# Reordering the attention steps of a state-space, attention and experts kernel by a table of begin times

## The chip, the cores and the metric

The kernel runs on one core of a Trainium2 chip. Times are device microseconds of one execution of the whole program. The core has five engines that each take their instructions in order and wait for one another through semaphores: TensorE (PE), VectorE (DVE), ScalarE (ACT), GpSimd (POOL) and SyncE (SP), which here issues all DMA transfers.

## The reference

```python
h = _L0_tok_ref(x, ...)                       # 3 state-space layers: (64, 750, 64) -> (64, 187, 64)
h = h + _L0_attn_ref(_layernorm(h), ...)      # the stage that is changed
h = h + _L0_ffn_ref(_layernorm(h), ...)       # 16 experts, top 2

# _L0_attn_ref, for 64 sequences of t = 187 rows and d = 64, h = 4 heads of 16:
x = (inputs - mu) * rsqrt(var + 1e-05) * ln_gamma + ln_beta        # a second normalisation
q, k, v = split_heads(x @ Wq.T + bq), split_heads(x @ Wk.T + bk), split_heads(x @ Wv.T + bv)
pos = (rel @ Wpos.T + bpos).reshape(t, t, h, hd)      # rel: encodings of the distance, clipped at 30
scores = ((q + u_bias) k + (q + v_bias) pos) / sqrt(hd)
attn = softmax(scores)
return (attn v).reshape(b, t, d) @ Wo.T + bo
```

## The kernel before

Three stages follow each other, each in a block of its own: `state_space_layers`, `attention`, `experts`. Attention handles one sequence of 187 rows at a time, as two halves of 96 partitions (96 and 91 rows). Its work is split into seven chains of steps, the lists of `ATTENTION`, numbered 0 to 6:

- 0: load (SP).
- 1: two normalisations, the layer norm outside and the one inside. Each is features (the sum, L970), centre (L974), square (L977), squares (L980) and variance (L983) on VectorE, root on GpSimd (a power of -0.5 of 96 x 2 numbers, L1256) and scale on VectorE (L987). The first leaves `xc`, the second `xn`. Then turn (a transpose on TensorE, L1290) and affine (ScalarE, L1129).
- 2: q (TensorE, L1298), q_out (ScalarE, L1136), rel (TensorE, L1305), rel_out (ScalarE, L1145), fill, kv (TensorE, L1311 and L1314), kv_out (VectorE, L1200 and L1201). All its products go through one PSUM bank, `ps_q`. fill is four GpSimd operations (L1265) that spread the clipped edges over `rel_sc`.
- 3: store_rel writes `rel_sc` to the DRAM tensor `spread` (L1083), load_pos reads it back skewed as `pos` (L1099), with the residual rows (L1100). There is one `spread` for all sequences.
- 4: two qk steps (TensorE, L1324), add (VectorE, `ps_s` in PSUM and `pos`, L1209), top (the maximum, L1215), shift (L1220), and four exp steps, one a head, on ScalarE (L1156).
- 5: inverse (L1226) and divide (L1232) on VectorE, four times probs (transposes on TensorE, L1332) and probs_out (ScalarE, L1163), context (TensorE, L1341), context_out (ScalarE, L1169), w_o (TensorE, L1348) and sum (VectorE, L1239).
- 6: store (SP).

In round i, chain k handles sequence i - k, so seven sequences are under way; buffers are rings of four. There are 64 rounds and six more. Each engine walks through its own steps of a round in one common order. `chains_order` sorts all steps by their begin, which is the sum of the extents (third number of a step) ahead of it in its chain; ties go by chain, then step.

Within a chain a step waits until the step ahead of it in the list is done, because a chain counts its finished steps in one semaphore (`normal_done`, `project_done`, `skew_done`, `score_done`, `output_done`). The first step of a chain waits in the same way for the last step of the chain for the sequence before; q, for instance, waits for the last step of chain 2 of the sequence ahead. A step that needs another chain waits for all of it (`count_through`): qk for chain 2, add for chain 3, inverse for chain 4.

By the begins before, VectorE's order in a round is features, inverse, divide, centre, square, squares, variance, scale, the second normalisation, add, top, kv_out, shift, sum. TensorE's is q, qk, probs, rel, qk, probs, turn, probs, kv, probs, context, w_o. ScalarE's ends with the fourth probs_out, exp, exp, context_out, exp, exp. GpSimd's is root, root, fill. SP's is load, store_rel, store, load_pos.

`EXPERT` is ordered by the same function; its steps are not changed.

Of the kernel before, what the change touches and what calls it, by code (L numbers as in the profile page):

```python
# [282 lines left out]
def state_space_layers(nc, ctx, x, weights, u_rows, scratch, hidden):  # L283
# [459 lines left out]
    def _(pe):  # L743
# [112 lines left out]
        def iteration(i):  # L856
            for what in iteration_plan(i):
# [16 lines left out]
HEADS, HEAD = 4, 16  # L874
# [11 lines left out]
LN_EPS = 1e-5  # L886


NORMALISE = [("features", 1, 0.3), ("centre", 1, 0.3), ("square", 1, 0.3), ("squares", 1, 0.3),
             ("variance", 1, 0.2), ("root", 1, 0.9), ("scale", 1, 0.3)]  # L890

ATTENTION = [
    [("load", 32, 2.3)],
    NORMALISE + NORMALISE + [("turn", 1, 0.8), ("affine", 1, 0.5)],
    [("q", 1, 1.5), ("q_out", 1, 0.9), ("rel", 1, 0.9), ("rel_out", 1, 0.9), ("fill", 1, 2.5), ("kv", 1, 1.3),
     ("kv_out", 1, 0.8)],
    [("store_rel", 32, 3.0), ("load_pos", 64, 3.0)],  # L900
    [(("qk", c), 1, 2.6) for c in range(2)] + [("add", 1, 1.7), ("top", 1, 1.7), ("shift", 1, 0.2)]
    + [(("exp", h), 1, 0.9) for h in range(HEADS)],
    [("inverse", 1, 0.2), ("divide", 1, 1.8)]
    + [((what, c, half), 1, 0.8) for c in range(2) for half in range(2) for what in ("probs", "probs_out")]
    + [("context", 1, 1.3), ("context_out", 1, 0.4), ("w_o", 1, 0.5), ("sum", 1, 0.3)],
    [("store", 32, 2.3)]]
RANKING = ("best", "equal", "rank", "lowest", "mark", "without")
EXPERT = [
    [("load", 32, 2.3)],
    NORMALISE + [("turn", 1, 0.9), ("turned", 1, 0.7)],  # L910
    [("logits", 1, 0.4), ("logits_out", 1, 0.3)]
# [4 lines left out]
    [("front", 0, 2.4)] + [(("pair", p), 2, 1.8) for p in range(EXPERTS // 2)],  # L916
    [("moe_out", 1, 0.6), ("turn_back", 1, 0.9), ("begin", 1, 0.4)]
    + NORMALISE + [("gamma", 1, 0.4), ("beta", 1, 0.4), ("sum", 1, 0.4)],
    [("store", 32, 2.3)]]


def chain_length(chain):
# [4 lines left out]
def count_before(chains, k, n, piece):  # L927

    return piece * chain_length(chains[k]) + sum(weight for _, weight, _ in chains[k][:n])
# [6 lines left out]

def chains_order(chains):

    begins = [(sum(extent for _, _, extent in chain[:n]), k, n) for k, chain in enumerate(chains)
              for n in range(len(chain))]  # L940
    return [(k, n) for _, k, n in sorted(begins)]


def walk(eng, chains, pieces, do):


    order = chains_order(chains)

    def iteration(i, place, j=None):
        for k, n in order:  # L950
            if not isinstance(i, int) or 0 <= i - k < pieces:
                turn = i // RING if isinstance(i, int) else j
                turn, at = turn + (place - k) // RING, (place - k) % RING
                do(k, n, chains[k][n][0], i - k, at, turn)

    full = -(-(len(chains) - 1 + RING) // RING)
    for i in range(full * RING):
        iteration(i, i % RING)
    with eng.Fori(full, pieces // RING) as j:
        for place in range(RING):  # L960
            iteration(j * RING + place, place, j)
    for i in range(pieces, pieces + len(chains) - 1):
        iteration(i, i % RING)


def normalise_step(dve, name, before, done, x, xc, square, total):

    wide = total[:, :, None].to_broadcast(list(x.shape))
    if name == "features":
        dve.tensor_reduce(total, x, mybir.AxisListType.X, ALU.add).then_inc(done, 1)  # L970
    elif name == "centre":

        dve.wait_ge(done, before)
        dve.scalar_tensor_tensor(xc, wide, -1.0 / E, x, ALU.mult, ALU.add).then_inc(done, 1)  # L974
    elif name == "square":
        dve.wait_ge(done, before)
        dve.tensor_tensor(square, xc, xc, ALU.mult).then_inc(done, 1)  # L977
    elif name == "squares":
        dve.wait_ge(done, before)
        dve.tensor_reduce(total, square, mybir.AxisListType.X, ALU.add).then_inc(done, 1)  # L980
    elif name == "variance":
        dve.wait_ge(done, before)
        dve.tensor_scalar(total, total, 1.0 / E, LN_EPS, ALU.mult, ALU.add).then_inc(done, 1)  # L983
    elif name == "scale":

        dve.wait_ge(done, before)
        dve.tensor_tensor(xc, xc, wide, ALU.mult).then_inc(done, 1)  # L987


def attention(nc, ctx, weights, hidden, spread, attended):  # L990
# [184 lines left out]
    def _(dve):  # L1175
# [5 lines left out]
        def do(k, n, name, b, place, turn):  # L1181
            before = count_before(chains, k, n, b)
            if k == 1:
# [8 lines left out]

                frm, to = (hx[:, place, :, :], xc[:, :, :]) if n < len(NORMALISE) else (xc[:, :, :], xn[:, :, :])
                normalise_step(dve, name, before, normal_done, frm, to, square[:, :, :], root[:, :])
# [160 lines left out]
def experts(nc, ctx, weights, attended, out):  # L1355
# [7 lines left out]
    def sem(name):  # L1363
        return ctx.enter_context(nc.semaphore(name))
# [52 lines left out]
    stored = [sem(f"stored_ffn{p}") for p in range(RING)]  # L1417
    chains = EXPERT
    blocks = BATCH * TOKENS // BLOCK
# [91 lines left out]
    def _(dve):  # L1511
# [4 lines left out]
        def do(k, n, name, blk, place, turn):  # L1516
            before = count_before(chains, k, n, blk)
            if k == 1 and n < len(NORMALISE):
                if n == 0:
# [79 lines left out]
            elif name == "begin":  # L1599
# [3 lines left out]
                   .then_inc(finish_done, 1)  # L1603
            elif k == 4 and first_of_finish <= n < first_of_finish + len(NORMALISE):
                dve.wait_ge(finish_done, before)
# [243 lines left out]
```

## Time and profile before

| | us |
|---|---|
| median of 3 runs | 9146.24 |
| lowest and highest | 9144.89, 9170.36 |
| profiled execution: its time | 9156.03 |
| profiled execution: its span | 9154.0 |
| first and last attention step on VectorE after the set-up begin at | 7112.5, 8237.6 |

The page of the profile gives, over the whole span: TensorE busy 74%, VectorE 79%, ScalarE 60%, GpSimd 67%. These are means over three stages with different limits. All times of the trace count from the start of the span. A timeline row tells when an operation began, how long it lasted, and in brackets how long its engine had been idle before it and who ended that; rows of a TensorE step can hold several instructions, whose lengths overlap with the next step's.

### The profile page before, as it was taken

The page shows a single profiled execution, that of the slowest core. Times are in us where ns is not written, and L with a number is a line of the kernel's source. Part 1 is how long each engine was busy: PE and PEld are TensorE (multiplying, and loading weights), DVE is VectorE, ACT ScalarE, POOL GpSimd, SP SyncE. Part 2 cuts the span into 40 slices and gives each one's busy share as a digit, 9 for nine tenths or more (in the row PEclk, how much of TensorE's full clock was granted, in tenths as well). Part 3 has the DMA queues.
Part 4 walks back from the last instruction along what each step waited for, and adds up shares of the span by engine and source line. Part 5 has one row for each costly group of instructions (what it writes and reads, how often), then busy time and mean ns, then how long its engine had stood idle before and what let it go on. Part 6 is the DMA issues. An engine that isn't in the chain of part 4 may idle for free. (4 is left out here: it accounts for less than half of the span.)

```text
span 9154.0 us, 129302 instructions
## 1 busy us (share of the span) xinstructions
PE 6795.5 (74%) x43074; PEld 2728.4 (30%) x43074; DVE 7222.4 (79%) x7063; ACT 5481.0 (60%) x11302; POOL 6174.1 (67%) x4103
## 2 busy tenths in 40 slices
PE   5777777777777777777777777777776677777888
PEld 1222222222222222222222222222222454443333
DVE  5888888888888888888888898888895555555555
ACT  4566666666666666666666666666664344443333
POOL 4788888888888888888888888888884222220000
PEclk8678777777777777777777787777775555558989
DMA  5778888878888888777788888888784333330000
GB/s 165 237 259 266 269 265 265 264 258 270 267 266 263 265 264 270 253 264 263 261 270 268 266 272 264 271 264 267 263 274 151 86 94 93 90 83 15 8 7 7
DMA packets 979162, 1937.61 MB, mean 212 GB/s; under 512 B 583752, under 2 KB 666701, under 8 KB 978589
## 3 DMA queue, kind: packets, MB, share of 16 engines
q1 hardware_dynamic: 978589, 1930.46, 65.0%
q8 instruction: 300, 4.92, 0.2%
q14 instruction: 273, 2.24, 0.1%
HBM read 1459.34 MB, written 438.45 MB: 207 GB/s over the span
## 5 line engine op out<-in xcount | busy, mean ns | idle before, releaser
L690 DVE TENSOR_TENSOR_SCAN h<-ps_d,b_x 128x750 f32<-128x750 f32 (+1 forms) x3584 | 5905.7, 1702 | 853.0 <-ACT ps_d L597 374.6
L597 ACT ACTIVATE ps_d<-ps_d,decay 128x750 f32<-128x750 f32 (+2 forms) x6144 | 3479.2, 621 | 2049.9 <-PE ps_d L821 2029.7
L727 POOL TENSOR_TENSOR b_x<-b_x,b_in 128x750 f32<-128x750 f32 x2048 | 3291.0, 1648 | 657.9 <-DMA b_x<-u_rows 482.0
L821 PE MATMUL ps_d<-stack,pick 96*128 96x238 bf16 (+6 forms) x9728 | 2175.0, 337 | 1233.3 <-DVE h L690 1161.8
L730 POOL TENSOR_TENSOR b_x<-b_x,b_in 128x750 f32<-128x750 f32 (+1 forms) x1536 | 2473.3, 1642 | 620.2 <-DMA b_x<-u_rows 619.1
L850 PE MATMUL ps_y<-h,c_out 128*32 128x256 f32 x21504 | 2050.0, 470 | 547.3 <-DVE h L690 327.6
L821 PEld LDWEIGHTS ps_d<-stack,pick 96*128 96x128 bf16 x9728 | 744.6, 105 | 2945.4 <-DVE h L690 1936.4
L615 ACT ACTIVATE y_sb<-ps_y 128x512 f32<-128x512 f32 (+1 forms) x1408 | 827.0, 587 | 224.3 <-PE ps_y L850 213.1
L850 PEld LDWEIGHTS ps_y<-h,c_out 128*32 128x32 f32 x21504 | 503.0, 121 | 1428.0 <-ACT y_sb L615 525.9
L1256 POOL TENSOR_TENSOR root<-root,power 96x2 f32<-96x2 f32 x128 | 89.3, 697 | 757.0 <-DVE root L983 757.0
L1634 POOL TENSOR_TENSOR root_ffn<-root_ffn,power_ffn 125x3 f32<-125x3 f32 x32 | 27.2, 849 | 708.6 <-DVE root_ffn L983 708.6
L1597 DVE TENSOR_TENSOR weighted<-ps_m,active 128x375 f32<-128x375 f32 x512 | 257.5, 545 | 301.9 <-ACT active L1479 300.3
L1163 ACT ACTIVATE probsT<-ps_t 96x384 f32<-96x384 f32 (+1 forms) x256 | 124.3, 486 | 413.8 <-PE ps_t L1332 413.8
L1479 ACT ACTIVATE active<-ps_h,b 128x375 f32<-128x375 f32 x512 | 261.4, 567 | 101.5 <-PE ps_h L1652 100.7
L1332 PE MATMUL ps_t<-ident_att,scores 96*96 96x96 f32 (+1 forms) x1024 | 219.7, 367 | 56.2 <-DVE scores L1232 51.6
L1659 PE MATMUL ps_m<-mix_parts,select 112*128 112x375 bf16 x512 | 158.5, 345 | 137.9 <-DVE weighted L1597 121.4
L1652 PE MATMUL ps_h<-xT_ffn,w 64*128 64x375 f32 x1024 | 252.0, 570 | 0.0
L1265 POOL TENSOR_TENSOR rel_sc<-rel_sc,nothing 96x260 f32<-96x260 f32 (+3 forms) x256 | 230.8, 929 | 13.5 <-ACT rel_sc L1145 13.4
L1689 PE MATMUL ps_o<-weighted,w 128*64 128x375 f32 x1024 | 232.8, 535 | 0.6 <-DVE weighted L1597 0.6
L1156 ACT ACTIVATE scores<-scores,top 96x187 f32<-96x187 f32 x512 | 224.8, 441 | 9.0 <-DVE top L1220 4.8
L769 PEld LDWEIGHTS ps_r<-halver,y_nat 64*128 64x128 f32 (+2 forms) x1152 | 190.6, 243 | 92.5 <-issue 61.9
L769 PE MATMUL ps_r<-halver,y_nat 64*128 64x32 f32 (+2 forms) x1152 | 213.2, 327 | 0.3
(158 smaller groups left out, 5666.7 us busy)
## 6 DMA issues: line engine op xcount, KB each, us to landing
b_x<-u_rows SPq DMA_DIRECT2D x1536, 750.0 KB, 5.7
y_scratch<-y_sb SPq DMA_DIRECT2D x384, 768.0 KB, 7.1
b_x<-u_rows SPq DMA_DIRECT2D x256, 748.0 KB, 5.9
spread<-rel_sc SPq DMA_DIRECT2D x128, 423.0 KB
y_scratch<-y_sb SPq DMA_DIRECT2D x128, 384.0 KB, 4.9
pos<-spread SPq DMA_DIRECT2D x128, 280.5 KB
stack<-part SPq DMA_DIRECT2D x96, 187.5 KB, 5.6
y_nat<-y_scratch SPq DMA_DIRECT2D x1024, 12.0 KB, 4.0
```

The source lines that it names most:

```text
L597: last = act.activation(d, d, ACT.Exp, scale=decay[:, stage, e:e + 1])
L615: act.activation(to, ps_y[:, 0:256 * segs], ACT.Copy).then_inc(y_copied, 1)
L690: dve.tensor_tensor_scan(h[:, g % 2, place * wide:(place + 1) * wide], ps_d[:, d_slot(stage, s), 0:wide], b_x[:, slot, half:half + wide], ...
L727: last = pool.tensor_tensor(b_u, b_u, b_in[0][:, 0:n], ALU.mult)
L730: last = pool.tensor_tensor(b_u, b_u, b_in[stage][:, None, 0:n].to_broadcast([128, f, n]), ALU.mult)
L769: last = pe.matmul(ps_r[:, a:a + rows // 2], y_nat[kind - 1][0:rows, c, :, :].rearrange("q b e -> q (b e)"), halver[0:rows, 0:rows // 2], ...
L821: last = pe.matmul(to[:, a:b], pick[:, r, :], stack[stage][:, q, a - j * n:b - j * n], start=True, stop=True)
L850: last = pe.matmul(to.rearrange("p (l e) -> p e l", e=GE), c_out[stage][:, piece, :, :].rearrange("p b l -> p (b l)"), states, start=True, ...
L1479: act.activation(active[:, p % 2, j, :], ps_h[:, p % 2, j, 0:tokens], ACT.Relu, bias=b1[:, e:e + 1]).then_inc(hidden_active, 1)
L1597: dve.tensor_tensor(weighted[:, p % 2, j, :], ps_m[:, j, 0:tokens], active[:, p % 2, j, :], ALU.mult)\
L1652: last = pe.matmul(ps_h[:, p % 2, j, 0:tokens], w1[rows, p, :], xT[rows, place, :], start=True, stop=True)
L1689: last = pe.matmul(ps_o[j * E:(j + 1) * E, 0:tokens], w2[:, 2 * p + j, :], weighted[:, p % 2, j, :], start=p == 0 and j == 1, stop=p == pa ...
```

## The change

The extents of `ATTENTION` are replaced by begins, one number for each step, and `chains_order` sorts by these. `normalise(at)` writes the begins of one normalisation from its start. In each normalisation another long VectorE step now lies between variance and scale: add in the first, top in the second. In chain 2, fill moves from before kv to the end. `EXPERT` keeps its extents, which `in_turn` sums into begins as before.

By the new begins VectorE's order is inverse, divide, features, centre, square, squares, variance, add, scale, features, centre, square, squares, variance, top, shift, scale, kv_out, sum. TensorE's is qk, qk, probs, q, probs, rel, probs, kv, probs, turn, context, w_o. ScalarE's is probs_out, q_out, probs_out, rel_out, probs_out, exp, exp, probs_out, exp, affine, exp, context_out. GpSimd's and SP's orders stay.

```diff
--- before.py
+++ after.py
@@ -886,26 +886,37 @@
 LN_EPS = 1e-5
 
 
+def normalise(at):
+
+    return [("features", 1, at), ("centre", 1, at + 0.3), ("square", 1, at + 0.6), ("squares", 1, at + 0.9),
+            ("variance", 1, at + 1.2), ("root", 1, at + 1.4), ("scale", 1, at + 3.2)]
+
+
+ATTENTION = [
+    [("load", 32, 0)],
+    normalise(1.9) + normalise(5.4) + [("turn", 1, 10.8), ("affine", 1, 11.8)],
+    [("q", 1, 2.9), ("q_out", 1, 4.6), ("rel", 1, 5.4), ("rel_out", 1, 7.3), ("kv", 1, 8.1), ("kv_out", 1, 10.0),
+     ("fill", 1, 10.5)],
+    [("store_rel", 32, 0), ("load_pos", 64, 3.0)],
+    [(("qk", 0), 1, 0), (("qk", 1), 1, 1.0), ("add", 1, 3.4), ("top", 1, 6.9), ("shift", 1, 8.55)]
+    + [(("exp", h), 1, at) for h, at in enumerate((8.8, 9.8, 11.0, 12.0))],
+    [("inverse", 1, 0), ("divide", 1, 0.2),
+     (("probs", 0, 0), 1, 2.0), (("probs_out", 0, 0), 1, 3.0), (("probs", 0, 1), 1, 4.5), (("probs_out", 0, 1), 1, 5.5),
+     (("probs", 1, 0), 1, 7.2), (("probs_out", 1, 0), 1, 8.2), (("probs", 1, 1), 1, 9.9), (("probs_out", 1, 1), 1, 10.85),
+     ("context", 1, 11.7), ("context_out", 1, 13.2), ("w_o", 1, 13.95), ("sum", 1, 14.8)],
+    [("store", 32, 0)]]
 NORMALISE = [("features", 1, 0.3), ("centre", 1, 0.3), ("square", 1, 0.3), ("squares", 1, 0.3),
              ("variance", 1, 0.2), ("root", 1, 0.9), ("scale", 1, 0.3)]
-
-
-
-
-ATTENTION = [
-    [("load", 32, 2.3)],
-    NORMALISE + NORMALISE + [("turn", 1, 0.8), ("affine", 1, 0.5)],
-    [("q", 1, 1.5), ("q_out", 1, 0.9), ("rel", 1, 0.9), ("rel_out", 1, 0.9), ("fill", 1, 2.5), ("kv", 1, 1.3),
-     ("kv_out", 1, 0.8)],
-    [("store_rel", 32, 3.0), ("load_pos", 64, 3.0)],
-    [(("qk", c), 1, 2.6) for c in range(2)] + [("add", 1, 1.7), ("top", 1, 1.7), ("shift", 1, 0.2)]
-    + [(("exp", h), 1, 0.9) for h in range(HEADS)],
-    [("inverse", 1, 0.2), ("divide", 1, 1.8)]
-    + [((what, c, half), 1, 0.8) for c in range(2) for half in range(2) for what in ("probs", "probs_out")]
-    + [("context", 1, 1.3), ("context_out", 1, 0.4), ("w_o", 1, 0.5), ("sum", 1, 0.3)],
-    [("store", 32, 2.3)]]
 RANKING = ("best", "equal", "rank", "lowest", "mark", "without")
-EXPERT = [
+
+
+def in_turn(chain):
+
+    begins = [sum(extent for _, _, extent in chain[:n]) for n in range(len(chain))]
+    return [(name, weight, begin) for (name, weight, _), begin in zip(chain, begins)]
+
+
+EXPERT = [in_turn(chain) for chain in [
     [("load", 32, 2.3)],
     NORMALISE + [("turn", 1, 0.9), ("turned", 1, 0.7)],
     [("logits", 1, 0.4), ("logits_out", 1, 0.3)]
@@ -916,7 +927,7 @@
     [("front", 0, 2.4)] + [(("pair", p), 2, 1.8) for p in range(EXPERTS // 2)],
     [("moe_out", 1, 0.6), ("turn_back", 1, 0.9), ("begin", 1, 0.4)]
     + NORMALISE + [("gamma", 1, 0.4), ("beta", 1, 0.4), ("sum", 1, 0.4)],
-    [("store", 32, 2.3)]]
+    [("store", 32, 2.3)]]]
 
 
 def chain_length(chain):
@@ -936,8 +947,7 @@
 
 def chains_order(chains):
 
-    begins = [(sum(extent for _, _, extent in chain[:n]), k, n) for k, chain in enumerate(chains)
-              for n in range(len(chain))]
+    begins = [(begin, k, n) for k, chain in enumerate(chains) for n, (_, _, begin) in enumerate(chain)]
     return [(k, n) for _, k, n in sorted(begins)]
```

## Rows read from the trace of the kernel before

**Rows 1.** Table of stretches; columns as printed in its head.

```profile
7157.00:8227.00 1070.00, 802.31 (x4366) 535.56 (x4366) 602.30 (x1221) 475.87 (x1629) 302.10 (x364) 0.52 0.35 91
```

**Rows 2.** VectorE timeline: start, length, engine, line, operation, tiles, idle before.

```profile
7157.39 0.20 DVE L1226 RECIPROCAL inverse<-sums 96x8 f32<-96x8 f32 x1 [3.88 <-ACT scores L1156]
...
8186.23 0.20 DVE L1226 RECIPROCAL inverse<-sums 96x8 f32<-96x8 f32 x1 [0.63 <-ACT scores L1156]
```

**Rows 3.** All engines' timeline, one round: the loop of waits.

```profile
7602.99 0.20 DVE L1226 RECIPROCAL inverse<-sums 96x8 f32<-96x8 f32 x1 [0.52 <-ACT scores L1156]
...
7604.86 0.28 DVE L974 SCALAR_TENSOR_TENSOR xc<-root,hx 96x128 f32<-96x128 f32 x1
...
7605.82 0.17 DVE L983 TENSOR_SCALAR root<-root 96x2 f32<-96x2 f32 x1
...
7606.80 0.29 DVE L987 TENSOR_TENSOR xc<-xc,root 96x128 f32<-96x128 f32 x1 [0.82 <-POOL root L1256]
...
7608.40 0.17 DVE L983 TENSOR_SCALAR root<-root 96x2 f32<-96x2 f32 x1
...
7609.30 3.61 POOL L1265 TENSOR_TENSOR rel_sc<-rel_sc,nothing 96x260 f32<-96x260 f32 x4
...
7612.97 0.99 PE L1311 MATMUL ps_q<-xT_att,w_k 65*128 65x187 f32 x2 [1.14 <-POOL rel_sc L1265]
...
7614.85 0.35 DVE L1200 COPY kT<-ps_q 128x187 f32<-128x187 f32 x1 [1.41 <-PE ps_q L1314]
...
7615.45 0.16 DVE L1220 TENSOR_SCALAR top<-top 96x8 f32<-96x8 f32 x1
...
7615.87 0.44 ACT L1156 ACTIVATE scores<-scores,top 96x187 f32<-96x187 f32 x1
...
7616.87 0.45 ACT L1156 ACTIVATE scores<-scores,top 96x187 f32<-96x187 f32 x1
...
7617.75 0.40 ACT L1169 ACTIVATE contextT<-ps_c,spare 128x192 f32<-128x192 f32 x1
...
7619.05 0.45 ACT L1156 ACTIVATE scores<-scores,top 96x187 f32<-96x187 f32 x1
...
7620.15 0.20 DVE L1226 RECIPROCAL inverse<-sums 96x8 f32<-96x8 f32 x1
```

**Rows 4.** Same timeline: steps that the change brings onto the path.

```profile
7609.36 0.70 DVE L987 TENSOR_TENSOR xn<-xn,root 96x128 f32<-96x128 f32 x1 [0.80 <-POOL root L1256]
7609.99 1.70 DVE L1209 TENSOR_TENSOR scores<-ps_s,pos 96x1496 f32<-96x1496 f32 x1
...
7611.73 1.71 DVE L1215 TENSOR_REDUCE top<-scores 96x8 f32<-96x1496 f32 x1
...
7618.20 0.90 PE L1348 MATMUL ps_c<-w_o,contextT 128*96 128x64 f32 x4 [0.67 <-ACT contextT L1169]
...
7619.14 0.29 DVE L1239 TENSOR_TENSOR result<-ps_c,residual 96x128 f32<-96x128 f32 x1 [3.54 <-PE ps_c L1348]
```

**Rows 5.** Part 5 of the page: the probs_out copies on ScalarE.

```profile
L1163 ACT ACTIVATE probsT<-ps_t 96x384 f32<-96x384 f32 (+1 forms) x256 | 124.3, 486 | 413.8 <-PE ps_t L1332 413.8
```

**Rows 6.** Groups by form, VectorE, 7200 to 8200: the first scale.

```profile
L987 DVE TENSOR_TENSOR xc<-xc,root 96x128 f32<-96x128 f32 x57 | 16.5, 289 | 46.5 <-POOL root L1256 46.5
```

**Rows 7.** Timeline of the same round, TensorE: probs, rel, q.

```profile
7605.00 0.87 PE L1332 MATMUL ps_t<-ident_att,scores 96*96 96x96 f32 x4 [0.77 <-DVE scores L1232]
...
7605.67 1.83 PE L1305 MATMUL ps_q<-p_pos,q_v 128*96 128x244 f32 x4
...
7618.90 1.59 PE L1298 MATMUL ps_q<-xT_att,w_q 66*128 66x192 f32 x4
```

**Rows 8.** Timeline of the same round, SP's queue: store_rel, load_pos.

```profile
7615.56 0.79 SPq L1083 DMA_DIRECT2D spread<-rel_sc  x2
...
7620.69 0.85 SPq L1099 DMA_DIRECT2D pos<-spread  x2
```

**Rows 9.** Timeline of a later round: probs at another granted clock.

```profile
7747.86 0.54 PE L1332 MATMUL ps_t<-ident_att,scores 96*96 96x96 f32 x4
```

## The prediction

> **What bounds the kernel now.** I read the page first: the state-space stage fills its first three quarters, then come attention and the experts. The change touches the order of the attention steps alone, so the second view is the table of stretches, cut at the stage: its rounds lie in 7157 to 8227, where TensorE is busy 75% of the time, VectorE 56%, ScalarE 44% and GpSimd 28%, at a mean granted clock of 0.52 [rows 1]. No engine is full, so the stage is bound by a loop of waits. Third, VectorE's timeline gives the pace: the step `inverse` starts at 7157.39 in its first round and at 8186.23 sixty rounds later, so 1028.84 / 60 = 17.15 us a round [rows 2].
>
> Fourth, the timeline of one round, read from one `inverse` (7602.99) to the next (7620.15), gives the loop [rows 3]. Step by step, from start to start:
> inverse and divide until the first centre 1.87; centre, square, squares until variance 0.96; variance until scale, with GpSimd's root between, 0.98; scale and the second normalisation until its variance 1.60; that variance until GpSimd's fill (its second root lies between) 0.90; fill until TensorE may begin kv 3.67; kv until kv_out 1.88; kv_out until shift 0.60; shift until exp0 0.42; exp0 until exp1 1.00; exp1 until context_out 0.88; context_out until exp3 1.30; exp3 until inverse 1.10. The sum is 17.16, the whole round. So the round is one serial walk over VectorE, GpSimd, TensorE, VectorE and ScalarE. Its two dear links are the roots (0.98 and 0.90, their variances of 0.17 included) and the fill: kv stands behind fill in the chain's count, kv_out behind kv, and shift behind kv_out in VectorE's queue, though shift needs only top, which had ended at 7613.44 [rows 3, 4].
>
> **The change part by part.** The instructions stay the same; only their order moves, on every engine, and fill changes places with kv and kv_out in its chain. EXPERT's begins are the same partial sums as before, so its order doesn't change.
>
> The new order on VectorE is inverse, divide, first normalisation as far as variance, add, scale, second normalisation as far as variance, top, shift, scale, kv_out, sum. On ScalarE the end of the round is exp0, exp1, the fourth probs_out, exp2, affine, exp3, context_out; TensorE's is the fourth probs, turn, context, w_o. sum still stands ahead of the next round's inverse. I lay this round down with the old gaps, from inverse = 0:
>
> - inverse and divide, then features (needs nothing of divide, like centre before): 1.87.
> - features until centre 0.32 (a dependent neighbour: the five links from scale to the second variance take 1.60 together [rows 3]); centre until variance 0.96: 3.15.
> - variance 0.17, then add at once: 3.32. variance until scale takes 0.98 with the root between them, and add lasts 1.70 [rows 3, 4], so the root is hidden with 0.8 us over; without add there it would cost 0.81.
> - add until scale 1.63 (add is 1.70 long, and an independent next operation begins 0.07 before the end, as add itself did behind scale [rows 4]): 4.95. Its sources are early: the scores for add follow the qk steps at the round's beginning.
> - scale until the second variance 1.60: 6.55. 0.17 until top: 6.72. top hides the second root.
> - top until shift 1.74 (as add until top, both long and dependent [rows 4]): 8.46. shift until exp0 0.42: 8.88.
> - exp0 until exp1 1.00; exp1 until the fourth probs_out 0.88; this copy 0.39 (0.49 long [rows 5], less 0.10: context_out, 0.40 long, lets exp2 in after 0.30, as it stands 1.30 before exp3 and an exp takes 1.00 of that [rows 3]); exp2 0.88; affine, also a ScalarE read of PSUM, 0.41; exp3 0.88 until context_out: 13.32.
> - context_out until w_o 0.45, w_o until sum 0.94 [rows 3, 4], sum until inverse, now a dependent neighbour, 0.32: 15.03.
>
> So the new round is 15.03 against 17.15, 2.12 less. By terms: the two roots give back 0.81 and 0.73, fill 3.67, kv 1.88 and kv_out 0.60, together 7.69. What comes onto the path in their place is features' link 0.32, add 1.63, top 1.74, and at the end of the round 6.15 from exp0 to inverse where it was 4.28, as two ScalarE copies, w_o and sum now lie on it: 5.56 in all. The difference of 2.13 is the same sum, but for rounding.
>
> The span holds sixty full rounds [rows 2], which give 60 x 2.12 = 127 us. The first five and last few are only partly filled: between nothing and 10 x 2.12 = 21; I take 3, since few chains run in them. Total 130.
>
> *What must stay hidden.* **Second scale and fill.** Before, the second scale took 0.70 where fill ran [rows 4]; the same operation beside no fill took 0.289 [rows 6]. It now lies ahead of fill, and follows shift, where nobody on the path waits for it; that stall had cost the old path nothing, as it lay beside fill. The Trainium skill, "SBUF — State Buffer", section "Who interferes with whom", says that a VectorE instruction with two SBUF inputs and a GpSimd one that reads SBUF exclude each other for the whole instruction, and that one with at most one SBUF input doesn't contend. The trace agrees: add and top, beside fill, took 1.70 and 1.71 [rows 4]. By that rule fill could now block divide, whose two inputs are in SBUF; it is a rival below.
>
> Where fill lies: **TensorE's part.** In full lengths without overlap, from inverse = 0: the first probs starts at 2.01 [rows 3, 7], and rel follows it by 0.67; so q at 2.68, probs 4.27, rel (q_out is then due) 5.14, probs 6.97, kv 7.84, ending with kv_out's start at 9.72. The fourth probs ends by 9.72 + 0.87 = 10.59. ScalarE wants it at 8.88 + 1.88 = 10.76. So TensorE's path has a slack of only 0.1 to 0.5; rows before show overlaps of 0.1 to 0.2 at each step, which speak for the larger one. kv_out until fill: 9.72 + 0.60 + 0.08 = 10.4; fill of 3.61 ends at 14.0. Divide begins at 15.27, a margin of 1.3.
> q of the next round must wait for fill, since fill is last in its chain: 14.0 against 15.03 + 2.68 = 17.7, no wait.
>
> **SP's queue.** store_rel now waits for fill (14.0), then the store for sum, load_pos for the written rows. Between the issue of store_rel and that of load_pos lie 5.13 us before [rows 8]. Its reading moves fewer bytes, so I bound it by the same 5.13. Four more issues come between, some 0.43 each as two take 0.85 [rows 8]: 1.7. The loop is 12.0, under 15.03. add wants the rows two rounds on, at 33.4, and has them at 14.0 + 12.0 = 26. Nothing added.
>
> The profiled execution has a span of 9154.0 and a time of 9156.03, which is 10 above the median 9146.24; what lies around the span is 2 us and untouched. The saving is taken off the median: 9146 - 130 = 9016.
>
> **The rivals.**
> 1. *The clock rises as well (chance 0.21).* The same four transposes took 0.87 us at 7605 and 0.54 at 7747.86 [rows 7, 9], the two levels 1.2 and 2.4 GHz; the stretch's mean of 0.52 says nearly always the lower. The longest stretch of TensorE without a stand grows from some 4 us to 9. If w_o runs at the upper level, its 0.94 falls by 0.35, and so does the round: 14.68, and 21 us more: 8995. With the whole of the ends' 21 it is 8978. Against it: w_o comes just behind a stand for context_out.
> 2. *TensorE's path takes over (0.14).* Slack is at most 0.5 over eight steps. If each of them is 0.15 longer than its row, the fourth probs_out and so exp2 slip by 0.8: round 15.8, gain 84, 9062. For it: no row shows these neighbours together. It is the upper end of the range.
> 3. *Fill meets divide (0.05).* Fill and divide touch once kv_out slips by over 1.3. A slip of that size lengthens rival 2's path as well, by 0.8 to 1.2, and divide then stands for the last of fill's pieces as the second scale did (0.70 for 0.289 [rows 4, 6]), up to 0.6, a sixth of the 3.61 [rows 3]: round 16.5, gain 60 x 0.65 = 39, 9107.
> 4. *Slower: the round trip of the skewed scores (0.03).* rel_sc goes to DRAM and comes back through one buffer on SP's queue, and the next store_rel must wait for the reading. If writing and reading took 17.2 or more together, with the issues, this loop would set the pace; at 17.6 us it is 60 x 0.45 = 27 us slower, 9173. It needs 5 us more than my bound, and could come only if transfers of two rounds queue up. Until then the loop ran inside 17.15 without holding anything.
> 5. *No change (0.02).* A wait that I don't see, in the semaphore counts, keeps the round at 17.1: 9146.
>
> **How the numbers follow.** The likeliest case, a round of 14.9 to 15.4, has 0.55; it gives 9000 to 9024 around 9016. The clock rival has 0.21 and ends at 8978. With the lower half of rival 2 they make the range 8978 to 9062, some 0.83. A measurement of this kernel can't tell less than 0.3% (27 us) from nothing. Cases 1, 2, 3 and the likeliest are faster by more than that: 0.95, of which I leave 0.01 to slips larger than priced; the same 0.03, slower 0.03.
>
> **What would show it.** In the profile after: inverse starts every 15.0 us; root hidden, so that neither scale names GpSimd as its releaser; second scale 0.29; kv without a wait for rel_sc; fill behind kv_out and before sum; ScalarE without a stand from exp0 to context_out. VectorE's stands should be two: ahead of kv_out and ahead of sum, for w_o. It is wrong if ScalarE stands before the fourth probs_out (rival 2), if divide is longer than 1.71 (3), or if add waits for a DMA (4).

## The result, and the profile after

The changed kernel takes 9011.51 us (median of 4 runs, 9004.37 to 9021.68) against 9158.3 for the kernel before in all its runs by then. The ratio is 0.984, with a 95% interval of 0.9818 to 0.9863, so 125 to 167 us less. The profiled execution took 9021.68 us with a span of 9019.9, 134.1 under the 9154.0 of before.

The table of stretches, cut where the rounds of attention lie, has this row after (columns as in [rows 1]: stretch, length, then busy time and instructions of PE, PEld, DVE, ACT and POOL, granted clock, DMA share, GB/s):

```profile
7157.00:8094.00 937.00, 788.75 (x4378) 553.46 (x4378) 579.42 (x1224) 461.52 (x1638) 305.85 (x368) 0.52 0.40 105
```

TensorE is busy 84% of it (788.75 / 937) where it was 75%, and the granted clock is still 0.52 [rows 1].

VectorE's timeline after, the first inverse and the one sixty rounds later, answers to [rows 2]:

```profile
7159.59 0.20 DVE L1236 RECIPROCAL inverse<-sums 96x8 f32<-96x8 f32 x1 [1.88 <-ACT scores L1166]
...
8053.18 0.20 DVE L1236 RECIPROCAL inverse<-sums 96x8 f32<-96x8 f32 x1
```

That is 893.59 / 60 = 14.89 us a round, where it was 17.15. The 134.1 us come together as follows: sixty rounds give 135.2; the filling of the pipeline, from the first features to the first inverse, takes 38.95 in place of 44.86; the end, from the sixty-first inverse to the last sum, 49.07 in place of 51.34. Against that, attention began 8.1 us later, as the state-space stage, which nothing changed, was that much longer in this execution, and the experts took 1.2 more.

One round of the changed kernel in the timeline of all engines answers to [rows 3] and [rows 4] (its lines lie 10 further down in the code, so L1236 is inverse, L993 variance, L1219 add, L1225 top, L1230 shift, L1275 fill, L1210 kv_out, L1173 probs_out, L1179 context_out, L1358 w_o, L1249 sum):

```profile
7636.13 0.20 DVE L1236 RECIPROCAL inverse<-sums 96x8 f32<-96x8 f32 x1
...
7639.26 0.17 DVE L993 TENSOR_SCALAR root<-root 96x2 f32<-96x2 f32 x1
...
7639.65 1.71 DVE L1219 TENSOR_TENSOR scores<-ps_s,pos 96x1496 f32<-96x1496 f32 x1 [0.22 <-DMA spread<-rel_sc]
...
7642.87 0.17 DVE L993 TENSOR_SCALAR root<-root 96x2 f32<-96x2 f32 x1
7642.97 1.71 DVE L1225 TENSOR_REDUCE top<-scores 96x8 f32<-96x1496 f32 x1
...
7644.71 0.17 DVE L1230 TENSOR_SCALAR top<-top 96x8 f32<-96x8 f32 x1
...
7644.91 0.45 ACT L1166 ACTIVATE scores<-scores,top 96x187 f32<-96x187 f32 x1 [0.83 <-DVE top L1230]
...
7645.61 0.35 DVE L1210 COPY kT<-ps_q 128x187 f32<-128x187 f32 x1 [0.51 <-PE ps_q L1324]
...
7646.36 3.56 POOL L1275 TENSOR_TENSOR rel_sc<-rel_sc,nothing 96x260 f32<-96x260 f32 x4 [2.56 <-DVE v L1211]
...
7646.81 0.47 ACT L1173 ACTIVATE probsT<-ps_t 91x384 f32<-91x384 f32 x1
...
7649.31 0.40 ACT L1179 ACTIVATE contextT<-ps_c,spare 128x192 f32<-128x192 f32 x1
...
7649.76 0.90 PE L1358 MATMUL ps_c<-w_o,contextT 128*96 128x64 f32 x4 [0.93 <-ACT contextT L1179]
...
7650.70 0.29 DVE L1249 TENSOR_TENSOR result<-ps_c,residual 96x128 f32<-96x128 f32 x1 [4.42 <-PE ps_c L1358]
7651.02 0.20 DVE L1236 RECIPROCAL inverse<-sums 96x8 f32<-96x8 f32 x1
```

add begins 0.39 behind the first variance where a scale had begun 0.98 behind it, and top 0.10 behind the second. The groups of the stage put no wait for GpSimd before either scale any more. exp0 follows shift by 0.20. kv_out comes when shift is long done, and fill behind it, off the walk: it is over at 7649.92, and the next inverse is at 7651.02. The walk then leaves VectorE for ScalarE (exp0 to context_out 4.40), TensorE (w_o 0.94) and comes back by sum.

### The profile page after: what moved, and what is told of

It reads as the page before. It is cut to its first block and busy times, and to the rows that moved or that the text cites. A ratio compares the mean times of both kernels' runs of the same rounds, so it can differ in the third digit from the quotient of the medians.

```text
span 9019.9 us, 129302 instructions
## 1 busy us (share of the span) xinstructions
PE 6795.7 (75%) x43074; PEld 2764.0 (31%) x43074; DVE 7202.5 (80%) x7063; ACT 5465.3 (61%) x11302; POOL 6174.1 (68%) x4103
## 5 line engine op out<-in xcount | busy, mean ns | idle before, releaser
L1275 POOL TENSOR_TENSOR rel_sc<-rel_sc,nothing 96x260 f32<-96x260 f32 (+3 forms) x256 | 229.5, 925 | 172.4 <-DVE v L1211 172.4
L1173 ACT ACTIVATE probsT<-ps_t 96x384 f32<-96x384 f32 (+1 forms) x256 | 123.2, 481 | 287.3 <-PE ps_t L1342 282.9
L1249 DVE TENSOR_TENSOR result<-ps_c,residual 96x128 f32<-96x128 f32 x64 | 18.4, 287 | 293.8 <-PE ps_c L1358 293.8
L1166 ACT ACTIVATE scores<-scores,top 96x187 f32<-96x187 f32 x512 | 225.1, 442 | 44.8 <-DVE top L1230 42.6
```

## The experiments

All times are compared with the kernel before on the same chip. "Round" is the mean of the sixty rounds in the trace of one profiled execution, from the first inverse, as above. It is the sharper measure, as it leaves the other two stages out. The diffs are cut to the steps that move; those of runs 1 and 2 are written against the begins that the old extents add up to.

| kernel | us, median | ratio to before, 95% | round, us |
|---|---|---|---|
| before | 9146 to 9170 | 1 | 17.15 |
| the change | 9011.5 | 0.984 (0.9818 to 0.9863) | 14.89 |
| 1: before, fill last | 9040.0 | 0.987 (0.9853 to 0.9888) | 15.19 |
| 2: before, roots covered | 9208.1 | 1.0061 (1.0042 to 1.0079) | 18.07 |
| 3: the change, roots bare | 9126.2 | 0.997 (0.9958 to 0.9982) | 16.85 |
| 4: the change, fill before kv | 9225.2 | 1.007 (1.0045 to 1.0095) | 18.23 |
| 5: the change, context_out before exp3 | 8986.0 | 0.9804 (0.9787 to 0.982) | 14.50 |
| 6: another order | 8961.4 | 0.9772 (0.9754 to 0.9789) | 13.82 |
| 7: the change, fill beside divide | 9184.1 | 1.003 (1.0017 to 1.0043) | 17.54 |
| 8: the change, no loop (one time) | 8986.5 | none | 14.69 |
| 9: other order, no loop | 8948.2 | 0.975 (0.9732 to 0.9768) | 13.69 |
| 10: the change, no loop, timed | 9008.3 | 0.9823 (0.9806 to 0.984) | 14.69 |

**1. Fill last, in the old order.** Only the place of fill is taken from the change.

```diff
 [("q", 1, 0), ("q_out", 1, 1.5), ("rel", 1, 2.4), ("rel_out", 1, 3.3),
- ("fill", 1, 4.2), ("kv", 1, 6.7), ("kv_out", 1, 8.0)]
+ ("kv", 1, 6.7), ("kv_out", 1, 8.0), ("fill", 1, 8.05)]
```

> The order of the kernel before on every engine, with one edit: fill comes last in its chain, behind kv_out. No root is covered. Theory A (the round is a serial walk, and the fill in it is the larger lever): kv no longer stands 3.67 us behind fill; the roots still cost 0.98 and 0.90, and kv and kv_out come early enough that shift follows top. The walk becomes inverse to the second variance 5.41, to scale 0.98, add, top and shift 3.4 more with 0.2 to 0.6 for kv_out in front, then ScalarE's 4.3 and back to inverse: 15.4 to 15.8 us a round, some 95 us under the kernel before. Theory B (the gain is the covering of the roots, as the change is described): a round stays at 17.0 to 17.2, the time within 0.3% of before.

The round is 15.19, a little under the range of theory A and far from theory B. Rows of two neighbouring rounds (L1231 inverse, L992 the second scale, L1205 kv_out, L1225 shift, L1168 the fourth probs_out, and L1161 exp0 of the second round):

```profile
7605.21 0.20 DVE L1231 RECIPROCAL inverse<-sums 96x8 f32<-96x8 f32 x1 [0.42 <-ACT scores L1161]
...
7611.58 0.29 DVE L992 TENSOR_TENSOR xn<-xn,root 96x128 f32<-96x128 f32 x1 [0.80 <-POOL root L1261]
...
7615.24 0.34 DVE L1205 COPY kT<-ps_q 128x187 f32<-128x187 f32 x1
...
7615.83 0.16 DVE L1225 TENSOR_SCALAR top<-top 96x8 f32<-96x8 f32 x1
7615.84 0.49 ACT L1168 ACTIVATE probsT<-ps_t 91x384 f32<-91x384 f32 x1 [1.69 <-PE ps_t L1337]
...
7631.28 0.45 ACT L1161 ACTIVATE scores<-scores,top 96x187 f32<-96x187 f32 x1 [1.30 <-DVE top L1225]
```

The scale still names GpSimd's root as what it waited 0.80 for. But kv_out begins 10.03 behind inverse, with no wait for TensorE, where it had waited until 11.86 behind it [rows 3], and shift follows by 0.59. So this one edit gives 1.96 of the 2.25 us that the whole change gives, with both roots bare. The rounds are of two kinds, 15.1 and 15.3. In the longer, as in the first round shown, exp0 stands behind the fourth probs_out on ScalarE, which waits for TensorE; in the shorter it waits for shift alone and follows it by 0.19. In the second round shown the third probs took 0.54 and the fourth 0.62, where the first round's took 0.88 and 0.85: TensorE ran at the upper of its two levels for a while, and the copy was done early.

**2. Roots covered, in the old order.** Only the places of add and top are taken from the change; the second qk step is moved ahead, as add needs it.

```diff
-(("qk", 1), 1, 2.6), ("add", 1, 5.2), ("top", 1, 6.9),
+(("qk", 1), 1, 0.5), ("add", 1, 1.45), ("top", 1, 4.05),
```

> The order of the kernel before, with add and top moved into the two root waits and the second qk step moved ahead for add; fill still stands before kv. Theory A: fill waits for the second root, which now comes later, as add (1.63) takes more than the 0.81 of the wait that it fills; kv, kv_out, shift and the exp steps follow fill, so the round grows by 0.8 to 1.0 us to about 18.0, and the time is some 50 us longer than before. Theory B: both waits of 0.81 and 0.73 are filled, so a round is 15.6 and the time some 90 us shorter.

The round is 18.07, so it grew by 0.92. In the timeline of one round (L1261 root, L1270 fill, L1316 kv):

```profile
7600.01 0.20 DVE L1231 RECIPROCAL inverse<-sums 96x8 f32<-96x8 f32 x1 [0.52 <-ACT scores L1161]
...
7606.55 0.69 POOL L1261 TENSOR_TENSOR root<-root,power 96x2 f32<-96x2 f32 x1 [2.78 <-DVE root L988]
7607.22 3.61 POOL L1270 TENSOR_TENSOR rel_sc<-rel_sc,nothing 96x260 f32<-96x260 f32 x4
7608.03 1.13 DVE L992 TENSOR_TENSOR xn<-xn,root 96x128 f32<-96x128 f32 x1
...
7610.88 0.99 PE L1316 MATMUL ps_q<-xT_att,w_k 65*128 65x187 f32 x2
```

The second root begins 6.54 behind inverse, and fill 7.21 behind it, where fill began 6.31 behind [rows 3]: 0.90 later, and everything behind fill with it. The walk goes through the second root and fill, and add, put ahead of the second normalisation, makes that root later by more than it saves. The second scale, beside fill, took 1.13.

**3. The change without the covers.** add and top stand behind both scales.

```diff
-("add", 1, 3.4), ("top", 1, 6.9)          # and the second scale at 8.6
+("add", 1, 8.3), ("top", 1, 8.5)          # and the second scale at 8.2
```

> The changed kernel, but add and top stand behind both scales, so each root wait is bare again. Theory A: variance to scale takes 0.98 in place of 0.26 to add, the second scale comes onto the walk ahead of add, so 1.6 to 1.9 us are added to 14.9: 16.5 to 16.8 us a round, 100 to 115 us longer than the changed kernel, still 25 to 40 us under the one before. Rival, that TensorE's path or its clock made the gain: that path is unchanged, so the round stays within 0.3 of 14.9.

The round is 16.85, 1.95 over the changed kernel and just above the range of theory A; TensorE's path and its mean granted clock (0.52) are those of the changed kernel, so they did not make the gain. VectorE's timeline about the second root (L988 variance, L992 scale, L1214 add):

```profile
7626.46 0.17 DVE L988 TENSOR_SCALAR root<-root 96x2 f32<-96x2 f32 x1
7627.43 0.29 DVE L992 TENSOR_TENSOR xn<-xn,root 96x128 f32<-96x128 f32 x1 [0.81 <-POOL root L1261]
7627.72 1.71 DVE L1214 TENSOR_TENSOR scores<-ps_s,pos 96x1496 f32<-96x1496 f32 x1
```

Variance to scale is 0.97 with a wait of 0.81 for root, and 0.98 in the first normalisation. add begins 1.26 behind this variance where top began 0.10 behind it. 0.98 - 0.30 (the mean from variance to add in the changed kernel) and 1.26 - 0.10 are 1.84 of the 1.95. So here, with fill out of the way, the covers are worth 1.9 us.

**4. The change with fill before kv.**

```diff
-("kv", 1, 8.1), ("kv_out", 1, 10.0), ("fill", 1, 10.5)]
+("fill", 1, 7.9), ("kv", 1, 8.1), ("kv_out", 1, 10.0)]
```

> The changed kernel, but fill stands before kv in its chain, as before. The roots stay covered. Theory A: kv waits for fill until about 11.4, the fourth probs and its copy come 3 us later, and as exp2 stands behind that copy on ScalarE the walk goes through it: about 18.2 us a round, slower than the kernel before by some 60 us. Theory B: the covers alone hold the gain, 14.9 us a round.

The round is 18.23. In the timeline (L1270 fill, L1225 shift, L1316 kv, L1168 the fourth probs_out):

```profile
7628.65 3.68 POOL L1270 TENSOR_TENSOR rel_sc<-rel_sc,nothing 96x260 f32<-96x260 f32 x4
7629.49 0.99 DVE L1225 TENSOR_SCALAR top<-top 96x8 f32<-96x8 f32 x1
...
7632.39 0.99 PE L1316 MATMUL ps_q<-xT_att,w_k 65*128 65x187 f32 x2 [3.93 <-POOL rel_sc L1270]
...
7634.91 0.49 ACT L1168 ACTIVATE probsT<-ps_t 91x384 f32<-91x384 f32 x1 [2.42 <-PE ps_t L1337]
```

TensorE stands 3.93 us before kv for fill, and ScalarE 2.42 before the fourth probs_out, with exp2 queued behind it. shift, beside fill, took 0.99 in place of 0.17; that was off the walk, which waits for the fourth probs_out.

Runs 1 to 4 together: moving fill is worth 1.96 in the old order with the roots bare and 3.34 in the new with the roots covered. Covering the roots costs 0.92 in the old order, where fill stands before kv, and gives 1.95 in the new, where it stands last. Neither part has a worth of its own; it depends on what the walk goes through. The rest of the reordering is a part too, and it costs: with fill last and the roots bare the old order takes 15.19 and the new one 16.85, 1.66 more. So behind the move of fill the whole remainder of the change, covers and all, gives 0.30. The old order with fill last and the roots covered was not run, nor the new one with fill before kv and the roots bare, so what the covers are worth in the old order once fill is out of the way is not shown.

**5. context_out before exp3.** The price that the change itself brought onto the walk, taken away.

```diff
-    + [(("exp", h), 1, at) for h, at in enumerate((8.8, 9.8, 11.0, 12.0))],
+    + [(("exp", h), 1, at) for h, at in enumerate((8.8, 9.8, 11.0, 13.5))],
```

> The changed kernel with exp3 moved behind context_out on ScalarE, nothing else. Theory A: w_o, sum and inverse no longer follow all four exp steps; in the changed kernel exp3 begins at 12.2 and context ends near 12.6, so context_out goes at 12.6, exp3 at 12.9 and sum at 14.0: a round of 14.3 to 14.5 against 14.9, some 25 to 35 us less. Rival, that the round is bound elsewhere (TensorE's queue, or VectorE): no change within 10 us.

The round is 14.50, 0.39 less. ScalarE's timeline (L1179 context_out, L1166 exp):

```profile
7652.55 0.42 ACT L1179 ACTIVATE contextT<-ps_c,spare 128x192 f32<-128x192 f32 x1 [0.36 <-PE ps_c L1351]
7652.87 0.44 ACT L1166 ACTIVATE scores<-scores,top 96x187 f32<-96x187 f32 x1
```

ScalarE now waits 0.36 for context, then exp3 runs beside w_o.

**6. Another order.** VectorE: inverse, divide, first normalisation with its root bare, add, top, second normalisation with shift between square and squares, kv_out over its root, scale, sum. ScalarE's end: exp0, fourth probs_out, exp1, exp2, context_out, exp3, affine. TensorE: qk, q, probs, qk, probs, rel, probs, kv, probs, context, turn, w_o.

```diff
-    normalise(1.9) + normalise(5.4) + [("turn", 1, 10.8), ("affine", 1, 11.8)],
+    [('features', 1, 7), ('centre', 1, 8), ('square', 1, 11), ..., ('turn', 1, 47), ('affine', 1, 48)],
```

The line is cut at the dots, and every other chain gets begins of the same kind, so that the engines walk in the orders above.

> The same instructions in another order, laid down by hand from the same link lengths: the first root bare, add and top right behind the first scale, kv_out over the second root, shift between square and squares of the second normalisation, the fourth probs_out behind exp0, context_out before exp3, affine last, turn behind context, q and the qk steps apart. Fill stays last in its chain. Theory A: 13.8 to 14.1 us a round, 50 to 65 us under the changed kernel, about 8955. Rival, that the covered roots are what makes the changed kernel fast: one bare root costs 0.8 again and the round is 15.5 or more.

The round is 13.82, the shortest of the orders tried. VectorE's timeline (L1231 inverse, L992 scale, L1205 kv_out):

```profile
7623.77 0.20 DVE L1231 RECIPROCAL inverse<-sums 96x8 f32<-96x8 f32 x1
...
7627.88 0.29 DVE L992 TENSOR_TENSOR xc<-xc,root 96x128 f32<-96x128 f32 x1 [0.82 <-POOL root L1261]
...
7632.95 0.35 DVE L1205 COPY kT<-ps_q 128x187 f32<-128x187 f32 x1
...
7637.39 0.20 DVE L1231 RECIPROCAL inverse<-sums 96x8 f32<-96x8 f32 x1
```

The first scale again waits 0.82 for root, so covered roots are not what makes an order fast. shift begins 8.61 behind inverse in the mean, and 8.48 in the changed kernel: what the bare root costs is nearly made up, as squares and variance of the second normalisation now come behind shift and not ahead of it, and add no longer begins late behind variance. The gain lies in the rest: from exp0 to the next inverse 5.01 us in the mean (4.84 in the round shown, one of the shortest), where the changed kernel took 6.21, as context_out, w_o and sum run beside exp3 and affine is last.

**7. Fill beside divide**, rival 3 of the prediction made to happen: kv_out, and so fill, moved behind sum.

```diff
-("kv", 1, 8.1), ("kv_out", 1, 10.0), ("fill", 1, 10.5)]
+("kv", 1, 8.1), ("kv_out", 1, 15.0), ("fill", 1, 15.2)]
```

> The changed kernel with kv_out moved behind sum on VectorE, so that fill begins as the next round's divide does, as in rival 3 of the prediction. If the two exclude each other, divide takes 2.1 to 2.6 us in place of 1.71 and fill 4.5 to 5.3 in place of 3.6; q, which waits for fill, begins later still, and the round is 16.5 to 17.5. If they don't, divide keeps 1.71 and fill 3.6, and the round is about 16.1, from kv_out on the walk and q's wait alone.

The round is 17.54, and the kernel slower than before. The timeline of one round (L1275 fill, L1242 divide, L984 centre, L987 square, L1308 q):

```profile
7611.79 5.13 POOL L1275 TENSOR_TENSOR rel_sc<-rel_sc,nothing 96x260 f32<-96x260 f32 x4 [7.86 <-DVE v L1211]
7611.86 2.12 DVE L1242 TENSOR_TENSOR scores<-scores,inverse 96x1496 f32<-96x1496 f32 x1
...
7614.21 1.00 DVE L984 SCALAR_TENSOR_TENSOR xc<-root,hx 96x128 f32<-96x128 f32 x1
...
7615.25 1.23 DVE L987 TENSOR_TENSOR square<-xc 96x128 f32<-96x128 f32 x1
...
7616.98 1.65 PE L1308 MATMUL ps_q<-xT_att,w_q 66*128 66x192 f32 x4 [2.07 <-POOL rel_sc L1275]
```

divide takes 2.12 in place of 1.71, centre 1.00 in place of 0.29 and square 1.23 in place of 0.29; fill takes 5.13 in place of 3.56, and q waits for it. The three held operations each have two inputs in SBUF (square reads one tile twice), while features, a reduction with one input that runs between divide and centre, kept its 0.27. The Trainium skill, "SBUF — State Buffer", section "Who interferes with whom", says that a VectorE instruction with two SBUF inputs contends with a GpSimd instruction that reads SBUF. The trace agrees. Taken alone, fill and the three would last 3.56 + 1.71 + 0.29 + 0.29 = 5.85; here all lie within the 5.13 of fill, so some part of them still overlaps.

Of the 2.65 us that the round has lost, these three hold 2.06. In the mean of the rounds, sum to inverse grew by 0.42, for kv_out between them, and exp0 to context_out by 0.21, since q began late and the fourth probs_out now waits for TensorE. The round is just above the 17.5 that was the upper end expected.

**8 and 10. No loop.** The attention rounds that a loop over four had walked through are written out one by one; the experts keep their loop (the diff leaves out the condition that tells the two apart).

```diff
-    with eng.Fori(full, pieces // RING) as j:
-        for place in range(RING):
-            iteration(j * RING + place, place, j)
+    for i in range(full * RING, pieces):
+        iteration(i, i % RING)
```

> The changed kernel with its attention rounds written out one by one in place of a loop over four. In the changed kernel one round in four is 15.1 and the others 14.8 to 14.9: VectorE begins inverse 0.63 after sum there, and 0.33 elsewhere. If the loop's end is the cause, the long round goes, and the mean falls by 0.08 to 0.2 us; if not, the pattern of four stays. The time changes by less than the measurement can tell.

> The kernel of the eighth run again, now timed: the changed kernel with its rounds written out. Its round was 14.69 against 14.89, so 12 us less than the changed kernel are expected, about 9000; the single time of 8986 was 25 less, which would have to come from the other stages.

The pattern of four goes: nearly all rounds are 14.66 or 14.67, two are 15.02, and the mean is 14.69. VectorE's timeline of one (L1240 inverse, L997 variance, L1223 add, L1253 sum):

```profile
7605.72 0.20 DVE L1240 RECIPROCAL inverse<-sums 96x8 f32<-96x8 f32 x1
...
7608.86 0.17 DVE L997 TENSOR_SCALAR root<-root 96x2 f32<-96x2 f32 x1
7608.97 1.71 DVE L1223 TENSOR_TENSOR scores<-ps_s,pos 96x1496 f32<-96x1496 f32 x1
...
7619.99 0.29 DVE L1253 TENSOR_TENSOR result<-ps_c,residual 96x128 f32<-96x128 f32 x1 [4.20 <-PE ps_c L1362]
7620.38 0.20 DVE L1240 RECIPROCAL inverse<-sums 96x8 f32<-96x8 f32 x1
```

sum to inverse is 0.39 here, and 0.33, 0.63, 0.32, 0.32 in four rounds of the changed kernel, 0.40 in the mean. So the long round was the loop's end, but the gain isn't from there: variance to add is 0.11 in place of 0.26 to 0.39, 0.30 in the mean. Why add begins later inside the loop wasn't tried. The timed run has a ratio of 0.9823 to the kernel before where the changed kernel has 0.984: 0.17%, some 16 us, where 12 were expected. The two intervals overlap for the most part, so the times alone don't show it; the rounds do. The eighth run was a single time, and the four of the tenth spread over 29 us.

**9. Both.** The order of run 6 without the loop.

> The other order of the sixth run with its attention rounds written out. If the loop costs each order the same 0.15 to 0.2 us a round, 13.82 becomes 13.6 to 13.7 and the time falls by some 10 us, to about 8950; if TensorE's queue hides it, the round stays at 13.8.

The round is 13.69, as expected if the loop costs this order some 0.15 as well, and the time 8948.2 us, the fastest kernel of the study: 2.5% under the one before, where the change gives 1.6%. Against run 6 the intervals of the ratios overlap, so of these two it is the round that shows the difference.

## Why the prediction was right, and which of its steps missed

**The loop of waits.** Right but for its last part, on which more below: runs 1 to 4 each change one part, and in each the round moved as the walk through the links says, three of them to the slower side of their base. That the walk through fill was the larger lever is shown by run 1.

**The new round.** 15.03 was forecast, 14.89 measured. Link by link, for the round shown: inverse to features 1.87 (forecast 1.87), features to the first variance 1.26 (1.28), variance to add 0.39 here and 0.30 in the mean (0.17), add to scale 1.63 (1.63), scale to variance 1.59 (1.60), variance to top 0.10 (0.17), top to shift 1.74 (1.74), shift to exp0 0.20 (0.42), exp0 to context_out 4.40 (4.44), to w_o 0.45, to sum 0.94 (0.94), to inverse 0.32 (0.32).

**The step that missed most** is "shift until exp0 0.42", and with it the last part of the walk before. In the same round of the kernel before, ScalarE's order puts exp0 behind the fourth probs_out, and that copy waited for TensorE:

```profile
7614.60 0.85 PE L1332 MATMUL ps_t<-ident_att,scores 96*91 96x96 f32 x4
...
7615.49 0.49 ACT L1163 ACTIVATE probsT<-ps_t 91x384 f32<-91x384 f32 x1 [3.13 <-PE ps_t L1332]
```

exp0 began at 7615.87 [rows 3], 0.38 behind this copy. Without such a copy in front exp0 follows shift by 0.20, as the changed kernel shows, and would have been due at 7615.65. So from kv the walk before went through the fourth probs and its copy, and not through kv_out and shift, as the prediction says. Both paths leave kv at the same time and end 0.22 apart, and the row at which they meet was read as the link of the wrong one; so the sum of 17.16 held, but 0.42 was carried into the new order, where the link is 0.20.

The second is "variance 0.17, then add at once", too short by 0.13 in the mean; and the loop's end, which lay in the shade of exp3 before, now costs 0.31 in one round of four. The miss of 0.22 on one side and these two, 0.13 and a quarter of 0.31, on the other nearly cancel. That 15.03 came so close to 14.89 is in part luck.

**The ends.** Taken as 3 us, between 0 and 21; they gave 8.2.

**TensorE's path and fill.** kv_out at 9.72 was forecast, and it came 9.48 behind inverse; fill ended 13.8 behind, forecast 14.0; in none of the sixty rounds did the fourth probs_out wait for TensorE, so rival 2 did not come.

**Rival 1, the clock**, did not come: 0.52 before and after, though TensorE is 84% busy, and w_o took 0.90 in the round shown, as before.

**Rival 3** was priced too low. It did happen once, in the first round of the changed kernel, whose timeline shows fill, four operations together, and divide:

```profile
7157.79 5.03 POOL L1275 TENSOR_TENSOR rel_sc<-rel_sc,nothing 96x260 f32<-96x260 f32 x4 [3.57 <-DVE v L1211]
...
7159.82 2.56 DVE L1242 TENSOR_TENSOR scores<-scores,inverse 96x1496 f32<-96x1496 f32 x1
```

fill took 5.03 and divide 2.56, and the round 15.55 where the next took 14.63. In the round shown above fill ends 1.3 ahead of divide, as forecast. But run 7 shows a round of 17.54 for full contact, where the prediction said 16.5 and still a gain. Divide's own share, 0.41, lay within the 0.6 allowed for it; centre and square, which come behind and lost 0.71 and 0.94, were not counted. Some 0.4 of run 7's loss belongs to its own edit, which puts kv_out between sum and inverse.

**Second scale and fill.** The second scale took 0.29, as forecast. What the prediction says of operations with one input in SBUF was too broad. The Trainium skill, "SBUF — State Buffer", section "Who interferes with whom", says that one with at most one SBUF input doesn't contend with GpSimd outside the 2-port perf modes, and that `tensor_scalar` can enter these. shift is such an operation, and beside fill it took 0.99 for 0.17 in run 4; which mode it ran in is not shown. In the changed kernel the two never met.

**SP's queue (rival 4)** added nothing: the waits before add that the profile puts to DMAs are in ten rounds and come to 2.5 us in the whole stage. In other rounds it puts the same 0.22 to ScalarE, and without the loop (run 8) add follows variance by 0.11, so even these need not be the queue's.

## What to carry to other kernels

Find the one serial walk that makes a round, add its links up until they give the measured round, and lay a new order down with the same links; then ask of each link what the instruction really waited for, as an in-order engine's earlier step can hide in it. A stall that is filled gives time back only if it lies on that walk: the same two covers cost 0.9 us a round in one order, where fill still stood on the walk, and gave 1.9 in another, where it didn't. After a reordering read the walk again, since it has gone elsewhere; here one exchange on ScalarE gave 0.4 us more.

## What the runs showed of the hardware

- Where fill on GpSimd met VectorE operations with two inputs in SBUF, both were held: fill took 5.03 to 5.13 us for 3.56, divide 2.12 to 2.56 for 1.71, centre 1.00 and square 1.23 for 0.29. add and top, with at most one, kept 1.70 and 1.71 beside fill [rows 4]. But shift, with one input and 96x8 numbers, took 0.99 beside fill for 0.17 (run 4), and the second scale right behind it, with two inputs and fill still running, only 0.28.
- A loop over four rounds isn't free. Two neighbouring rows of sum and inverse inside it, and two at its end, in the changed kernel:

```profile
7605.82 0.29 DVE L1249 TENSOR_TENSOR result<-ps_c,residual 96x128 f32<-96x128 f32 x1 [4.29 <-PE ps_c L1358]
7606.15 0.20 DVE L1236 RECIPROCAL inverse<-sums 96x8 f32<-96x8 f32 x1
...
7620.60 0.29 DVE L1249 TENSOR_TENSOR result<-ps_c,residual 96x128 f32<-96x128 f32 x1 [5.02 <-PE ps_c L1358]
7621.23 0.20 DVE L1236 RECIPROCAL inverse<-sums 96x8 f32<-96x8 f32 x1 [0.34 <-DVE result L1249]
```

The first pair lies 0.33 apart, the second 0.63. The kernel before paid less for it: its first rounds, written out, took 17.07, those in the loop 17.16.
- TensorE's mean granted clock did not simply follow its busy share: it was 0.52 in the rounds at 75% busy (before) and at 84% (after). Over 7200 to 8050 in run 1 it was 0.56 at 80%, and over 7200 to 7970 it was 0.57 at 88% in run 6 and 0.59 at 87% in run 9.
